# Reordering one pipeline slot of a fused scan kernel: gates ahead of the turn of y, router and first gate ahead of the W_x products

### What does this kernel compute?

```python
proj = hidden_states @ W_in.T
x, gate = proj[..., :D_IN], proj[..., D_IN:]        # D_IN = 1024
x = silu(causal_conv4(x))
ssm = x @ W_x.T                                     # 32 + 16 + 16 columns
ts, Bm, Cm = rms_norm of each of the three parts
dt = softplus(ts @ W_dt.T + b_dt)
state = state * exp(dt * A) + (dt * x) * B          # a scan over 2048 tokens, 16 states
y = (sum of state * C over the states + x * D) * silu(gate)
x_res = x_res + ga * (y @ W_out.T)
# experts, on the normalised result
logits = h @ router_W.T                             # 8 experts, the best 2
mid = (h @ lora_A) * weights of the best 2
out = h @ base_W.T + (mid @ lora_B) * 2
```

### What does the change do?

On TensorE, gates 4 and 5 of chunk i go ahead of the turn of y of the chunk before at step 0. Gate 0 of the next chunk and the router of the chunk before move from step 18 to step 17, ahead of the second turn of y (y is turned twice, at steps 16 and 17) and so of the W_x products. ScalarE's router copy and its tanh of gate 0 stand ahead of its copy of the W_x result; VectorE's sg of gate 0 moves from step 20 to step 19. The expert choice, `router_exp`, `gap_of` and `weigh` keep their steps. On GpSimd `rms_pow` moves from step 24 to step 23. No operation is added or removed.

```diff
--- before.py
+++ after.py
@@ -65,9 +65,9 @@
 XT_AT = {6 + m: (m,) for m in range(KI)}
 T4_AT = {12: (0,), 14: (1,)}
 YA_AT = {16: (0,), 17: (2,)}
-RA_AT = 18
+RA_AT = 17
 WX_AT = 17
-GA_AT = {18: (0,), 19: (1,), 20: (2,), 21: (3,)}
+GA_AT = {17: (0,), 19: (1,), 20: (2,), 21: (3,)}
 TSB_AT = 22
 DT_AT = {23: (0, 1), 24: (2, 3), 25: (4, 5), 26: (6, 7)}
 MID_AT = 26
@@ -1517,11 +1517,15 @@
                     turn_h(i, s - 1)
                 elif st > JOIN_AT + 2:
                     turn_h(i, s)
+                if s == 0:
+                    for m in GB_AT[0]:
+                        gate_tile(i, m)
                 if p is not None:
                     for m in YB_AT.get(s, ()):
                         turn_y(p, m)
-                for m in GB_AT.get(s, ()):
-                    gate_tile(i, m)
+                if s:
+                    for m in GB_AT.get(s, ()):
+                        gate_tile(i, m)
                 if n is not None:
                     for t in T3_AT.get(s, ()):
                         turn_in_a(n, t)
@@ -1530,6 +1534,12 @@
                 if p is not None:
                     for q in WO_AT.get(s, ()):
                         out_projection(p, q)
+                if p is not None and s == RA_AT:
+                    pe.wait_ge(S["t4_lo"], p * TT + TT)
+                    router(p)
+                if n is not None:
+                    for m in GA_AT.get(s, ()):
+                        gate_tile(n, m)
                 for m in YA_AT.get(s, ()):
                     turn_y(i, m)
                 if n is not None and s == WX_AT:
@@ -1541,12 +1551,6 @@
                         turn_in_b(p, t)
                 if n is not None and s == TSB_AT:
                     turn_tsb(n)
-                if n is not None:
-                    for m in GA_AT.get(s, ()):
-                        gate_tile(n, m)
-                if p is not None and s == RA_AT:
-                    pe.wait_ge(S["t4_lo"], p * TT + TT)
-                    router(p)
                 if n is not None:
                     for m in DT_AT.get(s, ()):
                         dt_tile(n, m)
@@ -1806,7 +1810,10 @@
                     x_in(n, m, False)
                 for m in at_slot(XT_AT, s, 3):
                     x_tanh(n, m, False)
+            if p is not None and s == RA_AT + 1:
+                router_in(p)
             if n is not None and s == WX_AT + 1:
+                gate_tanh(n, 0)
                 ss_in(n)
             if n is not None and s == WX_AT + 2:
                 squares(n)
@@ -1815,11 +1822,10 @@
                     high(p, t, S["t4_mm"], S["t4_hi"], h4_h, ps_o[:])
             if n is not None and s == TSB_AT + 1:
                 tsb_in(n)
-            if p is not None and s == RA_AT + 1:
-                router_in(p)
             if n is not None:
                 for m in at_slot(GA_AT, s):
-                    gate_tanh(n, m)
+                    if m:
+                        gate_tanh(n, m)
                 for m in at_slot(DT_AT, s):
                     dt_abs(n, m)
                 if s == 23:
@@ -1835,7 +1841,7 @@
                     dt_log(n, 1)
                 if s == 30:
                     nc.scalar.preload_act_table_set("exp_and_others")
-            if p is not None and s == RA_AT + 4:
+            if p is not None and s == RA_AT + 5:
                 router_exp(p)
             if p is not None and s == MID_AT + 1:
                 mid_in(p)
@@ -2010,9 +2016,9 @@
                 dt_add(i, 1, first)
             if p is not None and s == 12:
                 inv_std_b(p)
-            if p is not None and s == RA_AT + 5:
+            if p is not None and s == RA_AT + 6:
                 gap_of(p)
-            if p is not None and s == RA_AT + 8:
+            if p is not None and s == RA_AT + 9:
                 weigh(p)
             if s == 12:
                 fold_carry(i, 1, first)
@@ -2027,7 +2033,7 @@
         def iteration(i, p, n, first):
             for s in range(STEPS):
                 db(i, s, first)
-                if n is not None and s == WX_AT + 7:
+                if n is not None and s == WX_AT + 6:
                     rms_pow(n)
                 if s >= AHEAD - 1 and on_pool(s - (AHEAD - 1)):
                     weigh_h(i, s - (AHEAD - 1))
@@ -2215,7 +2221,7 @@
                     mean_squares(n)
                 if n is not None and s == WX_AT + 5:
                     rms_apply(n)
-                if p is not None and s == RA_AT + 2:
+                if p is not None and s == RA_AT + 3:
                     choose(p)
                 if p is not None:
                     for q in at_slot(BASE_AT, s):
```

### Where does the old version spend its time?

How to read it: one execution, slowest core, us unless ns; L and a number is a source line. 1 busy time by engine, 2 the same in 40 slices (tenths; PEclk the granted TensorE clock), 3 DMA queues, 4 the chain that set the end, 5 groups by cost and what they waited for, 6 DMA issues and landing times.

```text
span 1636.0 us, 25296 instructions
## 1 busy us (share of the span) xinstructions
PE 1405.6 (86%) x8781; PEld 1003.6 (61%) x8781; DVE 1260.7 (77%) x1688; ACT 920.0 (56%) x2465; POOL 1077.8 (66%) x959
## 2 busy tenths in 40 slices
PE   6789999999998597798798788889789879877677
PEld 4466767777676475576466566657557646655543
DVE  6675665556332598998998999899899899899983
ACT  3333333233213766875875867777586587685640
POOL 0352223222123788898898798898989889879870
PEclk9699999999999798899999999999899999999587
DMA  9421231101001201100300200110110030020001
GB/s 356 132 101 52 86 104 52 53 26 40 26 2 32 65 1 52 40 1 1 104 1 1 80 25 1 53 52 1 49 56 1 1 104 1 1 65 27 1 1 39
DMA packets 32531, 77.17 MB, mean 47 GB/s; under 512 B 3810, under 2 KB 4866, under 8 KB 31892
## 3 DMA queue, kind: packets, MB, share of 16 engines
q1 hardware_dynamic: 32404, 75.55, 13.7%
HBM read 66.99 MB, written 8.55 MB: 46 GB/s over the span
## 4 chain that ended last, share of the span: by engine, by line
PE 27%; DVE 21%; ACT 9%; issue 9%; POOL 3%; DVEq 0%; ACTq 0%; POOLq 0%
DVE h L2075 12%; DVE acc L2088 7%; PE ps_h L1422 4%; PE ps_o L1446 4%; ACT ps_a L1625 3%; PE ps_h L1410 3%; PE ps_m L1361 2%; PE ps_m L160 2%; PE ps_m L162 2%; PE ps_m L161 2%; POOL dbu L1900 2%; PE ps_m L1385 1%; POOL h L1922 1%; PE ps_s L1432 1%; PE ps_m L1458 1%
## 5 line engine op out<-in xcount | busy, mean ns | idle before, releaser
L2075 DVE TENSOR_TENSOR_SCAN h<-ps_a,carry,dbu 128x512 f32<-128x512 f32 x512 | 628.2, 1270 | 50.1 <-ACT carry L1638 26.0
L1900 POOL TENSOR_TENSOR dbu<-dtu,b_all 128x1024 f32<-128x1024 f32 x256 | 603.5, 2357 | 43.4 <-DVE h L2075 29.9
L1625 ACT ACTIVATE ps_a<-dt,a_neg 128x256 f32<-128x256 f32 (+1 forms) x1024 | 445.7, 471 | 156.2 <-DVE h L2075 155.6
L1422 PE MATMUL ps_h<-ident,h 128*128 128x128 f32 x1536 | 232.6, 295 | 119.9 <-DVE acc L2088 105.7
L1422 PEld LDWEIGHTS ps_h<-ident,h 128*128 128x128 f32 x1536 | 185.7, 151 | 177.8 <-DVE h L2075 147.4
L2088 DVE SCALAR_TENSOR_TENSOR acc<-ps_h,c_cur,acc 128x512 f32<-128x512 f32 x384 | 268.5, 741 | 7.7 <-PE ps_h L1422 7.4
L710 POOL TENSOR_TENSOR hid_l<-hid,hid_h 128x256 f16<-128x256 f32 (+1 forms) x88 | 77.0, 877 | 159.0 <-ACT hid_h L601 158.9
L1922 POOL TENSOR_TENSOR h<-h,c_all 128x1024 f32<-128x1024 f32 x64 | 150.6, 2354 | 13.2 <-ACT carry L1638 13.2
L593 ACT ACTIVATE sil<-ps_gu 128x256 f32<-128x256 f32 (+1 forms) x88 | 34.0, 387 | 180.1 <-PE ps_gu L162 180.1
L160 PE MATMUL ps_m<-h_h,wi_h 128*128 128x256 f16 x440 | 122.4, 278 | 5.6 <-PEq L150 2.4
L161 PE MATMUL ps_m<-h_l,wi_h 128*128 128x256 f16 x440 | 121.7, 277 | 0.0
(11 more groups left out here) (345 smaller groups left out, 2891.6 us busy)
## 6 DMA issues: line engine op xcount, KB each, us to landing
b_all<-bt_scratch SPq DMA_DIRECT2D x32, 512.0 KB, 6.9
wm<-in_wmod SPq DMA_DIRECT2D x7, 1024.0 KB, 5.1
wo<-in_wmod SPq DMA_DIRECT2D x5, 1024.0 KB, 9.9
xa<-in_x SPq DMA_DIRECT2D x8, 512.0 KB, 4.4
stage<-in_W_in SPq DMA_DIRECT2D x4, 1024.0 KB
x_scratch<-x SPq DMA_DIRECT2D x8, 512.0 KB, 3.1
c_all<-bt_scratch SPq DMA_DIRECT2D x8, 512.0 KB, 6.2
x<-x_scratch SPq DMA_DIRECT2D x8, 512.0 KB, 3.7
```

The source lines that it names most:

```text
L1422: tr = pe.transpose(ps_h[:, t, j * P:(j + 1) * P], h[:, s % RING, j, t * P:(t + 1) * P], W["ident"][:])
L1625: ex = nc.scalar.activation(ps_a[:, j, j % 2:], dt[:, m, j % 2:], ACT.Exp, scale=a_neg[:, m, st:st + 1])
L1900: nc.gpsimd.tensor_tensor(dbu[:, s % AHEAD], dtu[:], b_all[:, st, :].unsqueeze(1).to_broadcast([P, DG, CH]), ALU.mult).then_inc(S["db_mul" ...
L2075: nc.vector.tensor_tensor_scan(h[:, s % RING, two].rearrange("p j t -> p (j t)"), ps_a[:, two].rearrange("p j t -> p (j t)"), dbu[:, s % A ...
```

### How fast was the old version?

| | before |
|---|---|
| time, median of 3 | 1638.97 us (1638.86 to 1642.34) |
| profiled execution: time, span | 1637.83 us, 1636.0 us |
| PE (TensorE matmul) busy | 1405.6 us, 86% |
| DVE (VectorE) busy | 1260.7 us, 77% |
| ACT (ScalarE) busy | 920.0 us, 56% |
| POOL (GpSimd) busy | 1077.8 us, 66% |
| chain that ended last | PE 27%, DVE 21%, ACT 9%, issue 9%, POOL 3% |
| from 800 to 1530 us: DVE scan waited for ACT carry | 19.3 us, 15 times |
| DVE scan waited for PE's joins of h (L1410) | 12.8 us, 17 times |
| DVE sg waited for ACT th | 15.8 us, 15 times |
| PE's turn of y (L1432) waited for DVE y, for DVE acc | 15.8 us, 5 times; 13.8 us, 11 times |

### What did the forecast say?

The prediction took VectorE's scans to set the pace in the scan stage. From 1638.97 us it took 16 for six iterations and 1 for the first, and added 1, giving 1623 us, range 1615 to 1634.

### Faster or slower?

The edit saved 2.4% of the run time.

The changed kernel takes 1601.69 us (median of 4 runs, 1598.3 to 1602.83) against 1640.65 us of the kernel before in the same session; the ratio is 0.9758, 95% interval 0.9737 to 0.978. That is 39.0 us less; 16 were forecast.

What follows compares the result with a forecast made beforehand.

Steps and rivals of the forecast that it cites:

- The turn and the W_x products start about 0.5 us later, and the first wait grows to about 3.7 us: Steps 17 to 22: W_x products start about 0.5 us later; VectorE's 3.22 us wait for them grows to about 3.7 us.
- the first iteration, with 2.7 us in place of 1: First iteration, which has gate 0 but no router: forecast to save about 1 us.
- The waits of 1.84, 0.74 and 0.64 us go, 2.7 us an iteration: VectorE, steps 17 to 22: three waits for late TensorE vanish, 3.2 - 0.5 = 2.7 us in each of six iterations.
- VectorE's work for gate 0: VectorE's sg, moved earlier: claimed to fall into its first wait, adding a little to the 2.7 us.
- 0 to 0.3 us an iteration: Step 0: gates fill 1.38 us of idle TensorE but turn y about 0.5 us later; net loss 0 to 0.3 us.
- Without the move of the power VectorE would wait for it: GpSimd's power, moved ahead of one product for a later scan: unmoved, VectorE would wait for it; no size given.
- The rival, 1646 us by W_x products that start later: Late W_x products hold ScalarE, the scan and GpSimd; each iteration loses 1 us, 1646 us; chance of slower 0.05.

### Why the time fell by 39 us where 16 were forecast

The direction was right and the size was not: 1623 us was forecast with a range of 1615 to 1634, and the kernel takes 1601.69.

- **The main cause, in two halves.** Ahead of the second turn of y TensorE waited 3.16 us for VectorE, while 3.6 us of work, router and gate 0 for the most part, stood behind the W_x products and made ScalarE and VectorE late. Moving them into the gap gives (1) the order: VectorE's waits of 1.84, 0.74, 0.64 and 0.94 us behind the products shrink to 0.15 and 1.22 in all; and (2) the clock: TensorE no longer falls to a granted clock of 0.50, and the W_x products take 3.67 us in place of 6.12. With the gap filled by useless products and the order untouched, the kernel took 1622.4 us, 18.9 less, and VectorE's wait for the products' result fell from 3.22 to 0.30 us. With the late products left out and the gap open, it took 1622.6 us, 18.7 less, and that wait stayed at 2.61 us in the same iteration. Together that is 37.6 of 39.0 us.
- **"The turn and the W_x products start about 0.5 us later, and the first wait grows to about 3.7 us": this step failed.** The turn started 0.30 us later behind VectorE's y, but it took 0.66 us in place of 1.12, so the W_x products started 0.16 us sooner; they ended 2.6 us sooner, and the wait went to 0.29 us. The forecast carried the products' 6.12 us over, as if a duration belonged to the instruction. It belonged to the clock: before, TensorE was busy 1.74 of the 6 us ahead, and the passes then ran at 0.50; after, 5.90 of 7 us, and they ran at 1.00. It could have been read in the trace of the kernel before, by the granted clock of the stretch and by the weight loads of these passes, which took 0.230 us each and take 0.137 now. The term left out is 2.9 us in each of six iterations, 17 us; with it the sum would have been 1606. Most of what remains is the first iteration, with 2.7 us in place of 1, and the part at step 0.
- **"The waits of 1.84, 0.74 and 0.64 us go, 2.7 us an iteration": right, though the closeness of the number is in part luck.** With the late work left out the waits behind the products fell by 2.85 us. But the forecast took 0.5 us off for a first wait that would grow, and it did not grow; and it left out the wait at the third gate, which rose from 0.94 to 1.22 us. As forecast, VectorE's work for gate 0 (0.39 us) went into the first wait.
- **Gates 4 and 5 ahead of the turn of y at step 0, "0 to 0.3 us an iteration" lost: wrong in sign, small in size.** The changed kernel without this part takes 1602.8 us, the same within the spread of the runs; but in the traces an iteration takes 127.34 us without and 127.10 us with it, a gain of 0.24. Added alone to the kernel before it gives 6.3 us, mostly because it shifts the half-clock stretch off part of the W_x products, which took 4.6 to 6.2 us there.
- **"Without the move of the power VectorE would wait for it": borne out, as far as it was run.** In the kernel before with the late work left out and the power (of the mean squares, on GpSimd) at its old place, VectorE waited 0.55 us for it; in the changed kernel it does not. The changed kernel with the power put back was not run.
- **The rival, 1646 us by W_x products that start later, did not come:** they started 0.16 us sooner behind VectorE's y, not later.

### What carries over to other kernels?

Before a duration on TensorE is carried over into a sum, look at the granted clock of its stretch. Here the products behind a wait of TensorE ran at half clock, and they were on the critical path though the wait was not. The work moved into that gap paid twice, once where it came from and once where it went; even useless products in the gap were worth 18.9 us of 1641. When splitting such a gain, use one run that only fills and one that only empties; each theory then has its own wait to answer for.

### What did the runs show of the hardware?

- Behind idle times of TensorE of 1.10 and 3.16 us, with 0.63 us of turns between them, the granted clock fell to 0.50, and it stayed there for 5 us and more behind the gap, into the W_x products, although TensorE was busy all through them (5.00 of 5 us). With the second gap filled it stayed at 1.00. The Trainium skill, "TensorE: Matmul & The Clock Gate", section "HAM oscillation", describes a loop whose waits slow each following burst anew; the trace agrees, the products took 6.12 us in one iteration after another.
- Here a fall of the clock cost time only where others waited for TensorE. The kernel before has a second one in each iteration, here in the busy time by stretch (clock 0.51):

```profile
1183.00:1190.00 7.00, 6.23 (x22) 4.49 (x21) 7.00 (x9) 6.61 (x18) 3.37 (x4) 0.51 0.46 184
```

  VectorE is busy for all of the 7 us. The changed kernel has a shorter one in some of its iterations and none in others, such as this one, at 1.00 from end to end:

```profile
880.00:1007.00 127.00, 109.96 (x703) 78.94 (x702) 121.99 (x154) 94.61 (x264) 116.68 (x100) 1.00 0.10 34
```

  Iterations with and without it take the same 127.10 us, so it costs nothing there. That it became shorter or rarer most likely explains why TensorE's busy time fell by 29.2 us over the whole kernel, where the W_x products and the turns in six iterations account for 6 x (2.45 + 0.46) = 17.5.
- The same products behind the same gap took between 4.58 and 6.17 us from one iteration to the next once the iteration had been shortened by some 0.24 us at another place. Most of a gain of 0.4% came here from such a shift, not from what the edit itself saves.
